# Routed expert rows weighted and added per token in DRAM by accumulating scatters, and the combining stage rewritten around one plain load

## The chip, the core and the metric

The kernel runs on one core of a Trainium2 chip. The core has TensorE (PE, matrix products), VectorE (DVE), ScalarE (ACT), GpSimd (POOL) and SyncE (SP, which issues most transfers here), each with a queue of its own that runs in order, and 16 DMA engines. The engines are ordered by semaphores written by hand. The metric is the device time of one execution in microseconds (us); lower is better.

## The reference

Four sequences of 1024 tokens of 256 features pass through four residual steps. The change touches the second.

```python
x = x + cross_attention(layernorm(x), ctx)           # 16 heads, 77 context rows
x = x + moe(layernorm(x))
x = x + fft_convolution(layernorm(x), ctx)           # a circular filter of 128 taps per feature
x = x + layernorm(x) @ sign(weight).T

def moe(x):
    probs = softmax(x @ router_w + router_b)
    topk_p, topk_i = top_k(probs, 2)
    topk_p = topk_p / topk_p.sum(-1)
    y = 0
    for e in range(8):                               # w1 256x1024, w2 1024x256
        y = y + combine[..., e] * (gelu((x @ w1[e] + b1[e]) * gate[e]) @ w2[e] + b2[e])
    y = y + sigmoid(shared_weight) * (gelu((x @ sw1 + sb1) * sgate) @ sw2 + sb2)
    return layernorm(y) * ln_g + ln_b
```

## The kernel before

It is one program of five stages, one function each: `attend`, `experts`, `combine`, `convolve`, `project`. Each is a block in which every engine runs its own `body(i, b)` for i = 0, 1, 2, ...; a wait such as `wait(pe, x_l, x_l.at(i, 1))` holds the engine until the semaphore has the count of step i. `paired` runs a body in a hardware loop over two steps; `attend` is written out.

`attend` works on 8 groups of 512 tokens. `place` (on DVE) picks the two experts of each token, their weights (`wts`) and the rows that the token gets in `xs_d`, a DRAM table sorted by expert (`slots`). POOL scatters the normalised rows there (`L559`, 64 indirect DMAs), padding rows are zeros. SP loads `xa` (`L468`), the rows of the next group. `keep_others` runs once, in the third step, and writes filter taps and zero rows to DRAM; what SP issues behind it is the next half of the queries (`L443`), their maxima (`L455`) and the next `xa`. In the last group, the tables of tiles are made: `tab[0]` is the expert of each of the MT = 39 tiles of 256 sorted rows, `tab[1]` its first row.

`experts` takes tile by tile. SP loads 256 rows (`e_xr`, two buffers), PE transposes them (`L1286`), ACT and DVE split them in a high and a low half-precision part (`e_xh`, `e_xl`, `L1355`), PE multiplies with `w1` (`L1299` to `L1301`, 48 matmuls), ACT applies GELU (`L1334`), DVE splits again (`L1362`, `L1364`), and PE multiplies with `w2` (`L1313` to `L1315`, 48 matmuls) one tile behind: body(i) on PE is transposes of tile i+1, u of tile i, y of tile i-1. PE reads the expert's number from memory into a register twice a body, `expert(pe, i)` and `expert(pe, i - 1)`, and waits for the sums to be read (`y_d`) before it reuses their bank. DVE's body(i) is `xl` of tile i+1, `gl` of tile i, `yo` of tile i-1 (`L1373`). SP stores `yo` (`e_yo`, two buffers) to `ys_d` (`L1235`). Meanwhile POOL splits the weights of experts 1 to 7 (`L1256`, `L1258`, `L1260`, eight chunks an expert, three instructions a chunk) and of the shared expert (`sw`). Behind the tiles DVE makes `yslots` (where each token's two results lie in `ys_d`), and the shared expert's scales.

`combine` takes 16 groups of 256 tokens. POOL gathers each token's two results from `ys_d` (`L1554`, four indirect DMAs of 128 rows a group), DVE copies their indices first (`L1630`); ACT scales one (`L1587`, `u`), DVE adds the other (`L1646`, `v`), while PE runs the shared expert on the same tokens; DVE adds it (`L1664`), takes statistics, POOL makes the reciprocal deviation (`L1542` to `L1547`), ACT normalises (`L1602`), DVE scales and adds `c_x` (`L1649`, `L1652`; POOL has added the bias to `c_x`, `L1565`), and the third layer norm follows (`L1607`, `L1609`, `L1669`). At the last three steps SP starts to load the filter matrices of `convolve` (`load_toeplitz`, two DMAs of 1 MB a block, four blocks in the ring).

Of the kernel before, what the change touches and what calls it, by code (L numbers as in the profile page):

```python
# [42 lines left out]
NSC = KD * SF // CH + NSF * D // CH  # L43

# [58 lines left out]
def build(nc, a):  # L103
# [19 lines left out]
    dram("xs_d", [ZROW + TR, D])  # L123
    dram("ys_d", [MT * TR, D])
# [12 lines left out]
    keep("slots", [P, NT, 2], I32)  # L137
    keep("wts", [P, NT, 2])
    keep("cnt", [P, E])
    keep("start", [P, E])  # L140
    keep("before", [P, E])
    keep("tab", [1, 2, MT + 1], I32)
    keep("yslots", [P, NT, 2], I32)
# [18 lines left out]
    mid("sgs", [P, 1])  # L162
# [18 lines left out]
def attend(nc, a, sig, names, last, spare, psum, g):  # L181

    (ident, rb, bq, lower, ones, iota8, sgn, kmod, slots, wts, cnt, tab, ws, wf) = (
        g[n] for n in ("ident rb bq lower ones iota8 sgn kmod slots wts cnt tab ws wf").split())
# [34 lines left out]
    h2 = mem("h2", [P, 2, GT, D])  # L219
# [13 lines left out]
    w0 = mem("w0", [P, GT])  # L233
    cum = mem("cum", [P, GT, E])
# [26 lines left out]
    zt = spare("zt", [P, D], F32)  # L261

    MM = MT + 1
    NM = T // TR
    before, start = g["before"], g["start"]
    tables = Memory(nc, g["tables_at"])
    zero = tables("zero", [P, D])
    ends = tables("ends", [1, E], I32)
    tiles = tables("tiles", [P, MM])
# [42 lines left out]
    extra = sig("extra")  # L312
    kx_st = sig("kx_st")
# [47 lines left out]
    cch = sig("cch", 27)  # L361
# [20 lines left out]
    with nc.Block() as block:  # L382
        @block.sync
        def _(sp):
# [21 lines left out]
            sp.dma_start(iota8[:, :], a["iota8"]).then_inc(o_in.sem, 16)  # L406
            sp.wait_ge(kh_done.sem, KD)
# [15 lines left out]
            def keep_others():  # L423
                sp.wait_ge(tw_lo.sem, 1)
                for part in range(2):
                    sp.dma_start(toe_d[part:part + 1, 0:TAPS], twp[0:1, part, 0, TAPS:2 * TAPS]).then_inc(kept_st.sem, 16)
                    sp.dma_start(toe_d[part, TAPS:].rearrange("(k p n) -> p k n", p=P, k=KD), twp[:, part]).then_inc(kept_st.sem, 16)
                sp.dma_start(xs_d[ZROW:ZROW + TR].rearrange("(k p) n -> p k n", p=P),
                             zt.unsqueeze(1).to_broadcast([P, 2, D])).then_inc(kept_st.sem, 16)

            def weights(e):

                if e == 5:
                    sp.wait_ge(extra.sem, 2)
                    sp.wait_ge(kept_st.sem, 5 * 16)
# [21 lines left out]
            def body(i):  # L457
# [27 lines left out]
                if has(c):  # L485
# [3 lines left out]
                    sp.dma_start(h2_d[c * GN:(c + 1) * GN, :].rearrange("(t p) n -> p t n", p=P), h2[:, c % 2]).then_inc(h2_st.sem, 16)  # L489
# [27 lines left out]
            sp.wait_ge(kept_st.sem, 5 * 16)  # L517

        @block.gpsimd
        def _(pool):  # L520
# [30 lines left out]
            def biased(i):  # L551
                wait(pool, xb_ld, xb_ld.at(i, 16))
                if i == 0:
                    pool.wait_ge(o_in.sem, 11 * 16)
# [37 lines left out]
        def _(act):  # L592
# [10 lines left out]
            def body(i):  # L603
                s, c = i + 1, i - 1
                for n in range(NU):
# [5 lines left out]
                    if 0 <= t < GT and has(s + 1):  # L611
                        normalise(s + 1, t)
                    if n == ACT_AT["y1"] and has(c):
# [25 lines left out]
                    if n in (ACT_AT["h2"], ACT_AT["h2"] + 1) and has(c):  # L639
# [6 lines left out]
                        for t in (2 * half, 2 * half + 1):  # L646
                            act.activation(h2[:, c % 2, t], x1[:, c % 2, t], ACT.Identity, bias=nbc[:, t:t + 1], scale=rsc[:, t:t + 1]).then_inc(h_c.sem, 1)
# [26 lines left out]
            for e in range(1, E, 2):  # L674
                end = act.value_load(ends[0:1, e:e + 1], min_val=0, max_val=ZROW - TR)
                act.dma_start(xs_d[bass.ds(end, TR), :].rearrange("(t p) n -> p t n", p=P), zero.unsqueeze(1).to_broadcast([P, TR // P, D])).then_inc(tail.sem, 16)

        @block.vector
        def _(dve):
# [65 lines left out]
            def place(i, n0):  # L745
# [6 lines left out]
                ch(dve.tensor_copy(wts[:, i * GT:(i + 1) * GT, 0], w0[:, :]))  # L752
                ch(dve.tensor_tensor(wts[:, i * GT:(i + 1) * GT, 1], eg[:, :], w0[:, :], ALU.mult))
                wait(dve, pf_d, pf_d.at(i, 1))
                tot = pfs[:, GT * E:].rearrange("p (t e) -> p t e", e=E)
                if i == NG - 1:
                    wait(dve, p_ex, p_ex.at(NG, 0))
                    dve.memset(zero[:, :], 0.0).then_inc(zero_d.sem, 1)
                ch(dve.tensor_copy(cum[:, 0], cnt[:, :]))
                for t in range(1, GT):  # L760
# [16 lines left out]
                for k in range(2):  # L777
                    ch(dve.tensor_copy(slots[:, i * GT:(i + 1) * GT, k], sf[:, k]))
# [29 lines left out]
            def second():  # L808

                dve.wait_ge(o_in.sem, 11 * 16)  # L810
# [3 lines left out]
            def third():  # L814

                dve.wait_ge(sw_in.sem, 2 * 16)
                dve.memset(zt[:, :], 0.0)
                dve.memset(twp[:, :, :, TAPS:], 0.0)
# [70 lines left out]
            for i in range(-1, NG + 2):  # L889
# [5 lines left out]
            ch(dve.tensor_scalar(full[:, :], tiles[:, 0:NM], float(TR), None, ALU.mult))  # L895
# [5 lines left out]
                                 full.unsqueeze(1).to_broadcast([P, E, NM]), ALU.is_gt))  # L901
# [8 lines left out]
            ch(dve.tensor_tensor(past[:, :, :], tiles[0:1].unsqueeze(2).to_broadcast([1, MM, E]),  # L910
                                 held[3][0:1].unsqueeze(1).to_broadcast([1, MM, E]), ALU.is_ge))
            ch(dve.tensor_tensor(before[:, :], held[3][:, :], held[0][:, :], ALU.subtract))
# [8 lines left out]
            ch(dve.tensor_tensor(local[:, :], tiles[0:1], first_of[:, :], ALU.subtract))  # L921
# [10 lines left out]
        def _(pe):  # L932
# [12 lines left out]
            def modulation():  # L945
                pe.wait_ge(vy_done.sem, 2 * B)
                pe.wait_ge(meanb_done.sem, KD * 4)
                pe.wait_ge(o_in.sem, 11 * 16)
# [19 lines left out]
            def attended(i, d):  # L968
# [4 lines left out]
                if (i, d) == (0, 0):  # L973
                    pe.wait_ge(vy_done.sem, 2 * B)
                    pe.wait_ge(o_in.sem, 11 * 16)
# [164 lines left out]
def experts(nc, a, sig, mem, psum, g, done):  # L1140
# [6 lines left out]
    tab, xs_d, slots, yslots, ident = (g[n] for n in ("tab", "xs_d", "slots", "yslots", "ident"))  # L1147
    sw, sgs, b2p, sgst, sgbt = (g[n] for n in ("sw", "sgs", "b2p", "sgst", "sgbt"))
    before, start = g["before"], g["start"]
    NS = NT * 2  # L1150
    shift = mem("shift", [P, E])
    jump = mem("jump", [P, E])
    sf = mem("tb_sf", [P, NS])
    from_e = mem("from_e", [P, NS, E])
    moved = mem("moved", [P, NS])
    to_f = mem("to_f", [P, NS])
    count = MT
    xr = mem("e_xr", [P, 2, TR // P, D])
# [861 lines left out]
```

## Time and profile before

| | us |
|---|---|
| timed runs | 1159.80, 1159.81, 1172.56 |
| median | 1159.81 |
| profiled execution | 1168.3 |
| its span | 1166.5 |
| mean granted TensorE clock | 0.878 of full speed |
| busy: PE, DVE, ACT, POOL | 945.6, 628.6, 511.4, 495.7 |

Of the span, `attend` takes up to about 369, `experts` up to 841, `combine` up to 1042, `convolve` up to 1118, `project` the rest. A granted clock of 1.0 is 2.4 GHz and one of 0.5 is 1.2 GHz. In a timeline each row has the start, the duration, engine, line, operation, output and input, the count of like instructions joined in the row, and in brackets the idle time of the engine just before and what ended it. PE's duration is the time through its pipeline; the distance of two starts says how fast it works.

### The profile page before, as it was taken

How to read it: one execution, taken by the hardware profiler on the slowest of the kernel's cores; microseconds unless marked ns; L12 is line 12 of the kernel's file. 1: busy time of each engine (PE TensorE's matmuls, PEld its weight loads, DVE VectorE, ACT ScalarE, POOL GpSimd, SP SyncE). 2: the span in 40 equal slices, each digit the busy share in tenths (PEclk: the TensorE clock that was granted, in tenths of full speed). 3: DMA queues.
4: the chain of work that ended last, by engine and by line, in shares of the span. 5: the costliest groups of instructions: out<-in, count | busy, mean ns of one | idle time of the engine just before them, and what ended most of it. 6: DMA issues, size and time to landing. Idle time of an engine off the chain costs nothing. (4 is left out here: it accounts for less than half of the span.)

```text
span 1166.5 us, 28084 instructions
## 1 busy us (share of the span) xinstructions
PE 945.6 (81%) x9160; PEld 711.2 (61%) x9161; DVE 628.6 (54%) x1460; ACT 511.4 (44%) x930; POOL 495.7 (42%) x632
## 2 busy tenths in 40 slices
PE   4899989999751899999999999999687678536565
PEld 2355555665541688888888888888565455325444
DVE  3545565536333566666545454445356777743257
ACT  2435554444410434343434343434265666545435
POOL 4033654224435999999400000000077888730034
PEclk9779999769865899999999999999988887757879
DMA  6554567535325311111111111111142323639913
GB/s 178 166 169 143 180 230 236 165 116 176 105 73 193 116 38 54 36 54 36 54 36 54 36 54 37 53 42 40 50 132 82 104 79 106 228 133 393 424 68 116
DMA packets 100058, 139.50 MB, mean 120 GB/s; under 512 B 9885, under 2 KB 86072, under 8 KB 95770
## 3 DMA queue, kind: packets, MB, share of 16 engines
q1 hardware_dynamic: 91714, 119.92, 30.8%
q0 software_dynamic: 6144, 16.79, 4.4%
q10 hardware_dynamic: 2136, 1.97, 0.5%
q8 instruction: 36, 0.59, 0.2%
q14 instruction: 28, 0.23, 0.1%
HBM read 97.93 MB, written 40.71 MB: 119 GB/s over the span
## 5 line engine op out<-in xcount | busy, mean ns | idle before, releaser
L1334 ACT ACTIVATE e_gel<-bank,e_gbt,e_gst 128x256 f32<-128x256 f32 x312 | 159.3, 561 | 70.8 <-PE bank L1301 70.8
L1313 PE MATMUL bank<-ws,e_gh 128*128 x624 | 170.4, 273 | 14.8 <-issue 9.2
L1299 PE MATMUL bank<-e_xh,ws 128*128 128x256 f16 x624 | 172.1, 276 | 0.1
L1300 PE MATMUL bank<-e_xl,ws 128*128 128x256 f16 x624 | 171.8, 275 | 0.0
L1301 PE MATMUL bank<-e_xh,ws 128*128 128x256 f16 x624 | 171.7, 275 | 0.0
L1314 PE MATMUL bank<-ws,e_gh 128*128 x624 | 170.4, 273 | 0.0
L1315 PE MATMUL bank<-ws,e_gl 128*128 x624 | 170.1, 273 | 0.0
L609 ACT ACTIVATE p<-bank 77x512 f32<-77x512 f32 x128 | 75.3, 592 | 142.8 <-PE bank L964 141.1
L559 POOL DMA_INDIRECT xs_d<-h,sc x64 | 63.3, 988 | 142.7 <-DVE sc L779 127.2
L1569 POOL MEMSET c_mhalf<- 128x2 f32 x1 | 0.1, 99 | 274.0 <-POOLq L1221 274.0
L1362 DVE CAST e_gh<-e_gel 128x1024 f16<-128x1024 f32 x78 | 67.9, 870 | 84.2 <-ACT e_gel L1334 84.1
L1326 ACT ACTIVATE e_xh<-bank 128x512 f16<-128x512 f32 x39 | 23.3, 597 | 201.6 <-PE bank L1286 201.6
L1364 DVE TENSOR_TENSOR e_gl<-e_gel,e_gh 128x1024 f16<-128x1024 f32 x78 | 109.6, 1405 | 2.7
L1554 POOL DMA_INDIRECT c_yk<-ys_d,c_ix x64 | 78.9, 1233 | 27.2 <-issue 16.8
L1373 DVE SCALAR_TENSOR_TENSOR e_yo<-bank,e_b 128x256 f32<-128x256 f32 x78 | 29.4, 419 | 103.9 <-PE bank L1315 103.9
L786 DVE TENSOR_REDUCE mx<-bank 128x4 f32<-128x308 f32 x128 | 55.3, 473 | 55.0 <-PE bank L1046 54.1
L1313 PEld LDWEIGHTS bank<-ws,e_gh 128*128 128x128 f16 x624 | 61.0, 98 | 31.9 <-issue 25.3
L1260 POOL TENSOR_TENSOR ws<-e_w,ws 128x512 f16<-128x512 f32 x56 | 73.7, 1316 | 4.7
L1299 PEld LDWEIGHTS bank<-e_xh,ws 128*128 x624 | 61.3, 98 | 18.6 <-issue 7.5
L1777 PE MATMUL bank<-toe,v_hc 128*32 128x128 f16 x1536 | 33.7, 263 | 45.9 <-ACT v_hc L1750 25.0
L1301 PEld LDWEIGHTS bank<-e_xh,ws 128*128 x624 | 61.6, 99 | 7.8
L1314 PEld LDWEIGHTS bank<-ws,e_gh 128*128 128x128 f16 x624 | 61.0, 98 | 8.1
(237 smaller groups left out, 2057.6 us busy)
## 6 DMA issues: line engine op xcount, KB each, us to landing
toe<-toe_d SPq DMA_DIRECT2D x32, 1024.0 KB, 13.8
wf<-in_w SPq DMA_DIRECT2D x16, 1024.0 KB, 8.8
e_xr<-xs_d SPq DMA_DIRECT2D x39, 256.0 KB, 2.7
ys_d<-e_yo SPq DMA_DIRECT2D x39, 256.0 KB, 2.2
q<-qx_d SPq DMA_DIRECT2D x32, 192.0 KB
xa<-in_x SPq DMA_DIRECT2D x8, 512.0 KB, 4.4
qx_d<-qh SPq DMA_DIRECT2D x32, 128.0 KB
x<-in_x SPq DMA_DIRECT2D x8, 512.0 KB, 5.3
```

The lines of the kernel that those rows point to most:

```text
L609: act.activation(p32[:, (i * NU + n) % XB], bank_s[n % 2][0:L, :], ACT.Exp, scale=QK_SCALE / PSC).then_inc(p_ex.sem, 1)
L1260: pool.tensor_tensor(out=parts[:, 1], in0=w64[:, :], in1=parts[:, 0], op=ALU.subtract).then_inc(w_lo.sem, 1)
L1299: pe.matmul(out, wh, xh[:, b, k], start=k == 0, stop=False)
L1300: pe.matmul(out, wh, xl[:, b, k], start=False, stop=False)
L1301: m = pe.matmul(out, wl, xh[:, b, k], start=False, stop=k == KD - 1)
L1313: pe.matmul(out, gh[:, 1 - b, f, at], wh, start=f == 0, stop=False)
L1314: pe.matmul(out, gh[:, 1 - b, f, at], wl, start=False, stop=False)
L1315: m = pe.matmul(out, gl[:, 1 - b, f, at], wh, start=False, stop=f == NF - 1)
L1334: act.activation(gel[:, f // 4, f % 4], bank_u[f // 2 % 2][:, (f % 2) * TR:(f % 2 + 1) * TR], ACT.Gelu, bias=gbt[:, b, f:f + 1], scale=gst ...
L1362: dve.tensor_copy(gh[:, b, part], gel[:, c]).then_inc(g_h.sem, 1)
L1364: dve.tensor_tensor(gl[:, b, part], gel[:, c], gh[:, b, part], ALU.subtract).then_inc(g_l.sem, 1)
L1554: pool.indirect_dma_start(out=yk[:, b, k, t], out_offset=None, in_=g["ys_d"][:, :], in_offset=bass.IndirectOffsetOnAxis(ap=ix[:, b, t, k:k ...
```

## The change

Results are no longer stored sorted and gathered per token. Each row of `xs_d` gets four more columns (DX = 260): the token's number, its first expert, the second weight, and first minus second weight. `weigh` (DVE, in `experts`) makes from them the token numbers `ix` and the weight `wt` of each row of a tile; DVE scales `yo` by `wt`, and POOL adds the rows to `ysum_d` at `ix` with two indirect DMAs (`put`), each put after the one before has landed. `yo` has 8 buffers, `ix` and `wt` 16. `ysum_d` is zeroed by one DMA in `keep_others`. The loops of `experts` and `combine` are written out on every engine. PE keeps the expert's register from one body to the next. In `combine` SP loads the routed sum of a group with one plain DMA (`routed`); `u`, `v`, the index copies and the gathers are gone, the steps behind the sum are one group later, groups run with the last block of tokens first, and `load_toeplitz` is called at i = 2, 5, 8, 11.

```diff
@@ attend, SP
                 sp.dma_start(xs_d[ZROW:ZROW + TR].rearrange("(k p) n -> p k n", p=P), padr[:, :, :]).then_inc(kept_st.sem, 16)
+                sp.dma_start(g["ysum_d"].rearrange("(k p) n -> p k n", p=P), zt.unsqueeze(1).to_broadcast([P, NT + TR // P, D])).then_inc(kept_st.sem, 16)
@@ attend, DVE, place
-                ch(dve.tensor_copy(wts[:, i * GT:(i + 1) * GT, 0], w0[:, :]))
-                ch(dve.tensor_tensor(wts[:, i * GT:(i + 1) * GT, 1], eg[:, :], w0[:, :], ALU.mult))
+                ch(dve.tensor_tensor(w1[:, :], eg[:, :], w0[:, :], ALU.mult))
+                ch(dve.tensor_copy(h2[:, i % 2, :, D], tok[:, i * GT:(i + 1) * GT]))
+                ch(dve.tensor_copy(h2[:, i % 2, :, D + 1], tif[:, :, 0]))
...
+                ch(dve.tensor_copy(h2[:, i % 2, :, D + 2], w1[:, :]))
+                ch(dve.tensor_tensor(h2[:, i % 2, :, D + 3], w0[:, :], w1[:, :], ALU.subtract))
@@ experts, SP
                 wait(sp, t_ps, t_ps.at(i, -1), True)
+                wait(sp, tail, tail.at(i - 1, 0))
...
-                if exists(i - 1, count):
-                    wait(sp, y_d, y_d.at(i - 1, TR // P), True)
-                    sp.dma_start(g["ys_d"][bass.ds((i - 1) * TR, TR), :].rearrange("(t p) n -> p t n", p=P), yo[:, 1 - b]).then_inc(y_st[1 - b].sem, 16)
@@ experts, POOL
+            def put(i):
+                wait(pool, y_f, y_f.at(i, TR // P))
+                wait(pool, acc, acc.at(i, 0))
+                for t in range(TR // P):
+                    pool.indirect_dma_start(out=g["ysum_d"][:, :], out_offset=bass.IndirectOffsetOnAxis(ap=ix[:, i % RI, t:t + 1], axis=0),
+                                            in_=yo[:, i % RY, t], in_offset=None, compute_op=ALU.add).then_inc(acc.sem, 16)
...
                 pool.sem_inc(w_in.sem, 1)
-            for n in range(NSC):
-                pool.wait_ge(w_ld.sem, 6 * 16)
-                split((E - 1) * NCK + n, g["swf"][:, n], sw[:, n])
+                put(e - 1)
+            pool.wait_ge(w_ld.sem, 5 * 16)
+            for i in range(E - 1, count):
+                put(i)
+                if 0 <= i - count // 2 < NSC:
+                    n = i - count // 2
+                    split((E - 1) * NCK + n, g["swf"][:, n], sw[:, n])
@@ experts, PE
-                    e = expert(pe, i)
+                    e = chosen[i] = expert(pe, i)
...
-                    e = expert(pe, i - 1)
+                    e = chosen.pop(i - 1)
@@ experts, DVE, behind xl of tile i+1, and at yo of tile i-1
+                    weigh(i + 1, 1 - b, e)
...
-                    wait(dve, y_st[1 - b], y_st[1 - b].at((i - 1) // 2, 0))
+                    r = (i - 1) % RY
+                    wait(dve, acc, acc.at(i - 1 - RY, 16 * TR // P))
...
+                    for t in range(TR // P):
+                        wait(dve, y_d, y_d.at(i - 1, t + 1))
+                        dve.tensor_scalar(yo[:, r, t], yo[:, r, t], wt[:, (i - 1) % RI, t:t + 1], None, ALU.mult).then_inc(y_f.sem, 1)
@@ combine, SP
+            def routed(i, b):
+                wait(sp, y_d, y_d.at(i - 1, 0), True)
+                sp.dma_start(yk[:, b], rows(g["ysum_d"][0:T], i, b)).then_inc(yk_ld[b].sem, 16)
...
-                if isinstance(i, int) and count - RING < i <= count:
-                    load_toeplitz(sp, g, i - (count - RING + 1))
+                if i > 0 and i % 3 == 2 and i // 3 < RING:
+                    load_toeplitz(sp, g, i // 3)
```

Three places show how the queues stand. SP in `attend`, at `keep_others`; before:

```order
L427 DMA toe_d<-twp 128x2x256
L428 DMA xs_d<-zt 128x2x256
L443 DMA q_98<-qx_d 48x8x256 [waits s_ps]
L443 DMA q_98<-qx_d 48x8x256
L455 DMA q_98<-mx_d 1x8x256 [waits m_st1]
L455 DMA q_98<-mx_d 1x8x256
L468 DMA xa<-in_x 128x4x256 [waits t_a]
```

and now:

```order
L436 DMA toe_d<-twp 128x2x256
L437 DMA xs_d<-padr 128x2x260
L438 DMA ysum_d<-zt 128x34x256
L452 DMA q_94<-qx_d 48x8x256 [waits s_ps]
L452 DMA q_94<-qx_d 48x8x256
L464 DMA q_94<-mx_d 1x8x256 [waits m_st1]
L464 DMA q_94<-mx_d 1x8x256
L477 DMA xa<-in_x 128x4x256 [waits t_a]
```

The write of 34 rows a partition stands ahead of the queries and of `xa`. PE in `experts`, from the last u matmul of tile i to the first y matmuls of tile i-1; before:

```order
L1301 MATMUL bank<-e_xh,ws 128x256
L1219 TENSOR_LOAD tab
L1219 ISA x2
L1313 ISA [waits e_g_l]
L1313 MATMUL bank<-ws,e_gh 128x256
```

and now:

```order
L1328 MATMUL bank<-e_xh,ws 128x256
L1340 ISA [waits e_g_l,e_y_d]
L1340 MATMUL bank<-ws,e_gh 128x256
L1341 ISA
L1341 MATMUL bank<-ws,e_gh 128x256
```

The read of `tab` is gone there. POOL in `experts`, at the end of one expert's splits; before, the splits of the next expert followed at once, now a put stands between:

```order
L1269 TENSOR_SCALAR e_w_5299<-wf 128x512 [waits e_w_lo]
L1271 TENSOR_SCALAR ws<-e_w_5299 128x512 [waits e_w_64]
L1273 TENSOR_TENSOR ws<-e_w_5299,ws 128x512 [waits e_w_hi]
L1280 DMA ysum_d<-e_yo,e_ix 4352x256 [waits e_w_lo,e_y_f]
L1280 DMA ysum_d<-e_yo,e_ix 4352x256
L1269 TENSOR_SCALAR e_w_5299<-wf 128x512 [waits e_w_lo]
```

Seven such pairs stand so, one behind each expert's splits, and the puts of tiles 7 to 38 follow. The wait on `e_acc` comes with the second pair.

## Rows read from the trace of the kernel before

**Rows 1.** Windows by stage: busy time (count) of each engine, granted clock, DMA share.
```profile
374.00:836.00 462.00, 440.60 (x3896) 375.49 (x3896) 250.83 (x352) 183.90 (x353) 177.10 (x175) 0.99 0.16 52
...
848.00:1000.00 152.00, 114.09 (x801) 82.30 (x801) 109.73 (x234) 95.82 (x175) 121.39 (x165) 0.83 0.34 103
```

**Rows 2.** PE's timeline in the experts: start, duration, line, count, idle before.
```profile
541.24 0.60 PE L1286 MATMUL bank<-ident,e_xr 128*128 128x128 f32 x4
541.67 0.27 PE L1299 MATMUL bank<-e_xh,ws 128*128 128x256 f16 x1
...
604.72 0.27 PE L1301 MATMUL bank<-e_xh,ws 128*128 128x256 f16 x1
605.48 0.28 PE L1313 MATMUL bank<-ws,e_gh 128*128 x1 [0.49 <-DVE e_gl L1364]
...
616.37 0.27 PE L1301 MATMUL bank<-e_xh,ws 128*128 128x256 f16 x1
616.95 0.28 PE L1313 MATMUL bank<-ws,e_gh 128*128 x1 [0.30 <-issue]
```

**Rows 3.** DVE's timeline in combine, one group of 256 tokens.
```profile
984.28 1.23 DVE L1658 TENSOR_TENSOR c_gl<-c_gel,c_gh 128x1024 f16<-128x1024 f32 x1
985.42 0.87 DVE L1664 SCALAR_TENSOR_TENSOR c_y<-bank,sgs,c_v 128x256 f32<-128x256 f32 x2
...
987.96 0.68 DVE L1636 TENSOR_TENSOR c_xl<-bank,c_xh 128x512 f16<-128x512 f32 x1
...
991.71 0.69 DVE L1649 TENSOR_TENSOR c_z<-c_z,c_lng 128x512 f32<-128x512 f32 x1
992.50 1.73 DVE L1652 TENSOR_TENSOR x<-c_z,c_x 128x512 f32<-128x512 f32 x1
...
995.15 1.21 DVE L1658 TENSOR_TENSOR c_gl<-c_gel,c_gh 128x1024 f16<-128x1024 f32 x1
```

**Rows 4.** SP's timeline in attention, the first load of `xa` behind `keep_others`.
```profile
146.45 0.44 SPq L468 DMA_DIRECT2D xa<-in_x  x1
```

**Rows 5.** A window of 2 us at the end of attention.
```profile
360.00:362.00 2.00, 0.00 (x0) 0.00 (x0) 0.00 (x0) 0.00 (x0) 1.48 (x2) 0.50 1.00 333
```

**Rows 6.** DVE's timeline at the same place.
```profile
151.77 1.41 DVE L682 BATCH_NORM_STATS2 sta<-xa 128x6 f32<-128x256 f32 x4 [1.54 <-DMA xa<-in_x]
```

**Rows 7.** PE's timeline, there and at the third and fourth tile of the experts.
```profile
154.08 1.99 PE L1018 MATMUL bank<-wo,y 128*128 128x256 f32 x8 [1.03 <-DVE y L696]
...
388.47 1.11 PE L1286 MATMUL bank<-ident,e_xr 128*128 128x128 f32 x4 [5.12 <-DMA e_xr<-xs_d]
...
402.31 0.60 PE L1286 MATMUL bank<-ident,e_xr 128*128 128x128 f32 x4
```

**Rows 8.** POOL's timeline: the end of the first expert's splits, the first shared one.
```profile
391.69 1.16 POOL L1260 TENSOR_TENSOR ws<-e_w,ws 128x512 f16<-128x512 f32 x1
...
553.70 0.62 POOL L1256 TENSOR_SCALAR e_w<-swf 128x512 f32<-128x512 f32 x1 [0.26 <-POOL ws L1260]
```

**Rows 9.** SP's timeline in the experts: stores of tiles 0, 14, 38, next stage.
```profile
403.40 0.40 SPq L1235 DMA_DIRECT2D ys_d<-e_yo  x1
...
565.88 0.40 SPq L1235 DMA_DIRECT2D ys_d<-e_yo  x1
...
836.53 0.37 SPq L1235 DMA_DIRECT2D ys_d<-e_yo  x1
840.94 0.37 SPq L1530 DMA_DIRECT2D c_lng<-in_lng  x1
```

**Rows 10.** POOL's timeline: last scatter of attention, first work of the experts.
```profile
362.74 0.96 POOL L559 DMA_INDIRECT xs_d<-h,sc  x1 [0.30 <-issue]
369.25 0.10 POOL L1262 MEMSET e_w<- 128x1 f32 x1 [5.55 <-POOLq L382]
```

**Rows 11.** Page, part 6: DMA issues, KB each, median us to landing.
```profile
ys_d<-e_yo SPq DMA_DIRECT2D x39, 256.0 KB, 2.2
```

**Rows 12.** POOL's timeline in combine: a gather.
```profile
984.50 1.82 POOL L1554 DMA_INDIRECT c_yk<-ys_d,c_ix  x1 [0.30 <-issue]
```

More of the change, by code:

```diff
@@ L261, in attend @@
     zt = spare("zt", [P, D], F32)
+    padr = spare("padr", [P, TR // P, DX])
+    sh = spare("sh", [P, 1])
+    she = spare("she", [P, 1])
+    she1 = spare("she1", [P, 1])
+    sgm = spare("sgm", [P, 1])
     MM = MT + 1
     NM = T // TR
-    before, start = g["before"], g["start"]
+    start = g["start"]
     tables = Memory(nc, g["tables_at"])
-    zero = tables("zero", [P, D])
+    pad = tables("pad", [P, TR // P, DX])
     ends = tables("ends", [1, E], I32)
-    tiles = tables("tiles", [P, MM])
+    tiles = tables("tiles", [P, MM + NM])
     full = tables("full", [P, NM])
@@ L1140, in experts @@
 def experts(nc, a, sig, mem, psum, g, done):
[L1147 to L1156, printed above, removed]
+    tab, xs_d, iota8, ident = (g[n] for n in ("tab", "xs_d", "iota8", "ident"))
+    sw, b2p, sgst, sgbt = (g[n] for n in ("sw", "b2p", "sgst", "sgbt"))
     count = MT
-    xr = mem("e_xr", [P, 2, TR // P, D])
+    xr = mem("e_xr", [P, 2, TR // P, DX])
     xh = mem("e_xh", [P, 2, KD, TR], F16)
@@ L1204, in experts @@
     y_d = sig("e_y_d", TR // P)
-    y_st = [sig(f"e_y_st{b}", 16) for b in range(2)]
+    y_f = sig("e_y_f", TR // P)
+    acc = sig("e_acc", 16 * TR // P)
+    tail = sig("e_tail", 5)
     w_64 = sig("e_w_64", 1)
@@ L1316, in body @@
                     m.then_inc(y_ps.sem, 1)
-            paired(pe, count, body)
+            for i in range(-1, count + 1):
+                body(i, i % 2)
         @block.scalar
@@ L1482, in combine @@
     x_ld = [sig(f"c_x_ld{b}", 16) for b in range(2)]
[L1483 to L1486 removed]
+    yk_ld = [sig(f"c_yk_ld{b}", 16) for b in range(2)]
     y_d = sig("c_y_d", G2)
@@ L1532, in _ @@
             load(0, 0)
-            paired(sp, count, body, 5)
+            for i in range(-1, count + 1):
+                body(i, i % 2)
             sp.wait_ge(c_ld.sem, 32)
@@ L1571, in _ @@
             pool.wait_ge(c_ld.sem, 32)
-            paired(pool, count, body, 5, 3)
+            for i in range(-1, count + 5):
+                body(i, i % 2)
         @block.scalar
@@ L1625, in stats, with wrap @@
                     dve.bn_aggr(mv[k][:, t], st[k][:, t]).then_inc(mvs[k].sem, 1)
-            def index(i, b):
-                wait(dve, yk_ld[b], yk_ld[b].at(i // 2, 0))
-                dve.tensor_copy(ix[:, b], tokens(slots, i, b)).then_inc(ix_d.sem, 1)
+            def wrap(h, done):
+                wait(dve, done, done.at(1, 1))
+                dve.tensor_copy(h[:, 0:B], h[:, NT:NT + B]).then_inc(wrap_d.sem, 1)
             def body(i, b):
+                if exists(i - 2, count):
+                    wait(dve, y_ps, y_ps.at(i - 2, 1))
+                    wait(dve, z_d, z_d.at(i - 3, 0))
+                    wait(dve, yk_ld[b], yk_ld[b].at(i // 2, 0))
+                    for t in range(G2):
+                        dve.scalar_tensor_tensor(ysum[:, b, t], bank_y[b][t][:, 0:D], sgs[:, 0:1], yk[:, b, t], ALU.mult, ALU.add).then_inc(y_d.sem, 1)
+                    wait(dve, y_d, y_d.at(i - 2, G2))
+                    stats(0, i - 2, lambda t: ysum[:, b, t])
                 if exists(i + 1, count):
@@ L1710, in body @@
                     m.then_inc(y_ps.sem, 1)
-            paired(pe, count, body, 5)
+            for i in range(-1, count + 5):
+                body(i, i % 2)
 def convolve(nc, a, sig, mem, psum, g):
```

274 lines of the change are left out of this document (122 added, 152 removed).

## The prediction

> **What bounds the kernel now.** I read the windows by stage first, then the timelines of the engines in the two stages that the change rewrites. In the experts TensorE is busy for 440.6 of 462 us at a granted clock of 0.99, so there only what stands in PE's queue counts [rows 1]. Within a tile its matmuls start 0.11 us apart, with one exception: between the last L1301 and the first L1313 the starts lie 0.76 us apart in odd tiles and 0.58 in even ones (four tiles looked at, one of each shown) [rows 2]. After the transposes L1286 the first L1299 starts 0.43 us later, which is what four transposes take, so there is no hole there [rows 2]. The DVE result named as the releaser belongs to the next tile and is not what L1313 needs: its wait is for the tile before, and in the even tile nobody is named. In combine no engine is full: in the window of 152 us DVE has 109.7, PE 114.1, POOL 121.4 [rows 1], and one group of 256 tokens takes 10.87 us from one L1658 to the next [rows 3]. POOL's share is mostly the four indirect gathers of a group, and DVE stands until they have landed. The profiled execution took 1168.3 us (span 1166.5), the median of the runs is 1159.81. The sum is made on the first and carried over as a difference.
>
> **Attention: the zeroing of `ysum_d`.** It is one DMA of 4352 rows of 1 KB, 4.46 MB, on SP's queue, right ahead of the loads of queries and of `xa` (L468, issued at 146.45 [rows 4]). At the 333 GB/s of the saturated window [rows 5] that is 13.4 us. DVE already waits 1.54 us for `xa`, whose statistics start at 151.77 [rows 6], and PE waits 1.03 us for a DVE result behind them (L1018 at 154.08 [rows 7]), so there is next to no cover. Some of the 13.4 us runs in the time that `xa` needs anyway; I take 10.3 us late for both engines. A stall costs a little more than itself, since PE comes back at half clock: after the 5.12 us at 388.47 the next tile took 13.84 us (to 402.31), 2.3 more than a usual one [rows 7]. Together **+12.6**, with ends of 6 (a part is caught up, as PE has holes elsewhere) and 18. The padding rows, the four added columns in `place`, and 1040 instead of 1024 bytes per scattered row in the saturated tail come to **+1.2** (0 to 4).
>
> **The experts on PE.** The second read of the expert's number ahead of the y matmuls (a `TENSOR_LOAD` and two ISA instructions between L1301 and L1313) goes. Why the same read shows no hole behind the transposes: there the sequencer runs ahead of a full queue, while ahead of L1313 it has just been held by its wait for the GELUs. Without it the first L1313 should start 0.1 to 0.2 us after the last L1301, so 0.4 to 0.6 us are saved in each of 38 tiles: 0.48 x 38 = **-18** (-13 to -22). The Trainium skill ("DMA: Bandwidth & Descriptors", Latency and other measured facts) gives about 600 ns as the floor of a `tensor_load`; by that figure it would be an estimated 23 us, and the trace's holes less the usual spacing, 0.47 and 0.65 us, stand on both sides of it. DVE's added work (five two-element operations and two scalings of 256 elements a tile, about 2 us) lies in a queue that is busy for 250.8 of 462 us [rows 1] and costs nothing by itself.
>
> **The experts on POOL: the ring of eight.** Here I expect a new wait. `put(e-1)` stands on POOL behind the eight splits of expert e, and only seven puts are issued until all splits are done. Now the splits of the first of them end at 392.85 (391.69 + 1.16) and those of the seventh at 553.4, ahead of the first shared one at 553.70 [rows 8]: 26.8 us an expert. In the changed kernel POOL then waits for tile 0's output, about 403.9 (its store now goes at 403.40 [rows 9], and a scaling is added), and each put adds two issues of 0.96 + 0.30 us, as the scatters show [rows 10], 2.6 with some allowance: put(0) ends at 406.5, and six rounds of 26.8 + 2.6 later, about 583, put(6) does. DVE stands still for part of that time, so splits run faster; I take 579, and 2.2 us more until it has landed, as the output store needed [rows 11]: 581. `yo` of tile 14 goes into the slot of tile 6 and so waits for that. PE has the tile's y ready at 565.1 now (its store goes at 565.88 [rows 9]), 558.4 after 14 tiles of 0.48 less. So DVE stands for over 20 us, between `gl` of tile 15 and `xl` of tile 17. PE runs on through one more tile (11.1 us and a bit, to 571.4), and stands until `xl` is made, some 2.4 us after the landing: 12 us. Tile 13 waits for put(5) in the same way, too shortly to stop PE for more than 2. With 1.5 for the late `gl` behind it and 2.3 for the clock [rows 7] this is **+18**. A put then takes about 4.8 us with its landing, under the 11.1 of a tile, so the lag is gone after one or two tiles. Ends: 6, when splits run at the 2.65 us that they show undisturbed, and 30, when each issue takes 1.82 us, as a gather beside DVE's work did [rows 12].
> The Trainium skill ("SBUF — State Buffer", Who interferes with whom) says that a cast or `tensor_scalar` of DVE in its two-port mode blocks GpSimd, descriptor generation included; the change adds two such scalings a tile in experts. The 1.82 us issue fits, since the one of 1.82 ran beside DVE's L1658 and L1664; if all puts took that, the sum would be 12 higher.
>
> **End of the experts.** Now the last store is issued at 836.53 and combine's first DMA at 840.94 [rows 9]. After: the scaling, then two indirect issues and their landing on POOL. From the last scatter of attention to POOL's next work it was 6.5 us (362.74 to 369.25 [rows 10]), and one more issue stands ahead. **+4** (2 to 7).
>
> **Combine.** From the rows: DVE now has between two L1658 the y sum with its statistics, the h3 remainder and `xl` (985.42 to 988.64: 3.22), the routed sum, z, x2 and its statistics, and L1658 (1.2) [rows 3]. The index copy, `v` and, on ACT, `u` go, and the waits for the gathers. What stays is 3.22 + 3.44 (991.71 to 995.15) + 1.14 = 7.8 us a group, of which 1.73 is an x2 that ran beside POOL's add; undisturbed it takes about 0.7. The chain outside DVE is longer than that by a little: SP issues load(i+3) only after x2(i-2), and PE transposes it in the next group. I take **8.2** (7.8 to 9.3). 15 intervals now 163.1 (15 x 10.87), after 15 x 8.2 = 123.0, less 6 since the first three groups have fewer late steps. `load_toeplitz` now lies between the loads of groups 2, 5, 8, 11 and the next: 2.1 MB each, 6.3 us at 333 GB/s [rows 5], of which I take 4.9 as late, 4 x 4.9 = 19.6 (0 to 25). The drain loses the wrap copies and `v`: -4.5. 123.0 - 6 + 19.6 - 163.1 - 4.5 = **-31** (-15 to -52). The later stages have four Toeplitz blocks loaded at their start before and after, and stay.
>
> **Sum.** 12.6 + 1.2 - 18 + 18 + 4 - 31 = -13.2. On 1168.3 that is 1155, on the median of 1159.81 it is **1147 us**. A measurement of this kernel can tell about 2%, 23 us, from no change.
>
> **Rivals.**
> *The ring holds* (chance 0.15): puts and splits run fast enough that put(6) has landed before 571, or POOL is not held by tile 0. Then the +18 goes: 1129. Against it: 26.8 us an expert is a mean over six experts, and the puts only add to it.
> *The loads of SP's queue stay hidden* (0.17): the zeroing delays DVE by half of what I take and the Toeplitz loads are read between groups. Then 6 and 15 to 20 us go: about 1124. For it: DMA is busy for only 0.34 of combine [rows 1]. Against: a 256 KB load behind about 4 MB stopped PE for 5.12 us at 388.47 [rows 7].
> *Combine doesn't shorten as DVE's sum says* (0.20): the chain of load, transpose and `xl` through a ring with one more transfer sets 9.5 to 10.5 us a group, as PE at a clock of 0.83 has 114 of 152 us of work there [rows 1]. 15 x 1.8 = 27 more: 1174, still no change by the 2%.
> *The accumulating puts are slow* (0.08), the slower side: each reads and writes 256 KB of DRAM and waits for the one before. From the point at which a put with its landing takes more than the 11.1 us of a tile, every tile from 14 on costs the difference, and the ring turns PE's bound into POOL's. At 14 us: 24 x 2.9 = 70 more, 1217; it crosses +2% at 12.6. The nearest row, the plain scatter at some 4.8 us with its landing [rows 10, 11], speaks against it; that it reads the destination too is not in any row.
> The forecast itself has 0.40.
>
> **Chances and range.** The forecast's own spread is about 15 us to each side, so a fifth of it falls below 1136.6: faster by over 2% 0.08 + 0.12 + 0.14 = 0.34; within 2% (to 1183) 0.56; slower 0.10. The range from 1115 to 1178 takes in the first three rivals and leaves out the fourth and both gains together.
>
> **What would show it.** Right: DVE idle about 15 us before `yo` of tile 14, released by a put, PE idle near 12 at the same place and nowhere else in the tiles; L1340 starting under 0.2 us after L1328; DVE idle about 10 us at the `xa` behind the zeroing; POOL nearly idle in combine, a group of about 8 us and four of about 13. Wrong: a hole ahead of L1340 that stays (then the wait or the fetch of instructions written out made it, and 18 us are missing), puts of over 11 us, or groups of over 9.5.

## The result: 1.0196 times the time before, outside the range

The changed kernel takes 1184.84 us (median of 4 runs, 1179.25 to 1188.70), the kernel before in the same sessions 1164.14: a ratio of 1.0196, 95% interval 1.0144 to 1.0249. It is slower beyond the noise; whether by more than 2% stays open. Forecast were 1147, between 1115 and 1178. The profiled execution took 1182.25 us, span 1180.4, clock 0.855 (before: 1168.3, 1166.5, 0.878).

Three events cut each profile into four stages: POOL's first instruction of the experts, SP's first DMA of combine, ACT's first copy for the convolution. In this table and below the stages are those of one profiled execution, the median and ratio those of the timed runs (before = 1). The profiles of `toe_act` and `one_read` are of executions slower than most of their kernels', so of these two only experts and combine are compared.

| kernel | attention | experts | combine | rest | median us | ratio (95%) |
|---|---|---|---|---|---|---|
| before | 369.2 | 471.7 | 201.7 | 123.9 | 1164.14 | |
| changed | 394.1 | 486.6 | 176.3 | 123.4 | 1184.84 | 1.0196 (1.0144 to 1.0249) |
| difference | +24.9 | +14.9 | -25.4 | -0.5 | | |

**Experts and combine by windows**, the changed kernel (columns as in [rows 1]; DVE is the third pair, POOL the fifth):

```profile
394.00:880.00 486.00, 440.38 (x3900) 383.60 (x3900) 323.49 (x633) 183.57 (x353) 303.20 (x259) 0.95 0.29 53
880.00:1057.00 177.00, 118.90 (x896) 89.62 (x896) 107.45 (x245) 99.49 (x178) 82.04 (x145) 0.81 0.36 121
```

**The y matmuls** of the changed kernel, PE's timeline, the last of `w1` and the first of `w2`, which answers to [rows 2]:

```profile
669.33 0.27 PE L1328 MATMUL bank<-e_xh,ws 128*128 128x256 f16 x1
669.44 0.27 PE L1340 MATMUL bank<-ws,e_gh 128*128 x1
```

0.11 us lie between them where it was 0.58 or 0.76. From the fourth tile on, and outside two places, the tiles are 11.06 us apart (before 11.58).

**The ring of eight output buffers.** POOL's timeline (put(6), then put(7)), DVE's, then PE's, changed kernel, the place that [rows 8, 9] pointed to:

```profile
609.19 1.57 POOL L1280 DMA_INDIRECT ysum_d<-e_yo,e_ix  x1 [0.84 <-POOL ws L1273]
611.07 1.57 POOL L1280 DMA_INDIRECT ysum_d<-e_yo,e_ix  x1 [0.30 <-issue]
615.56 1.55 POOL L1280 DMA_INDIRECT ysum_d<-e_yo,e_ix  x1 [2.92 <-DMA ysum_d<-e_yo,e_ix]
```

```profile
587.13 0.76 DVE L1424 SCALAR_TENSOR_TENSOR e_yo<-bank,e_b 128x256 f32<-128x256 f32 x2 [16.22 <-DMA ysum_d<-e_yo,e_ix]
...
590.04 0.68 DVE L1404 TENSOR_TENSOR e_xl<-bank,e_xh 128x512 f16<-128x512 f32 x1
...
615.00 0.76 DVE L1424 SCALAR_TENSOR_TENSOR e_yo<-bank,e_b 128x256 f32<-128x256 f32 x2 [16.98 <-DMA ysum_d<-e_yo,e_ix]
...
616.75 0.69 DVE L1404 TENSOR_TENSOR e_xl<-bank,e_xh 128x512 f16<-128x512 f32 x1
```

```profile
591.05 0.39 PE L1326 MATMUL bank<-e_xh,ws 128*128 128x256 f16 x1 [9.45 <-DVE e_xl L1404]
...
617.78 0.39 PE L1326 MATMUL bank<-e_xh,ws 128*128 128x256 f16 x1 [13.16 <-DVE e_xl L1404]
```

DVE stands 16.2 and 17.0 us, each time until a put has landed, and PE 9.45 and 13.16 us until DVE has made `xl`. From transposes to transposes these two tiles took 23.01 and 26.43 us: 27.3 more than two usual ones. The page's group of puts:

```profile
L1280 POOL DMA_INDIRECT ysum_d<-e_yo,e_ix x78 | 126.3, 1619 | 162.1 <-DVE e_yo L1429 97.5
```

An issue takes 1.55 us at the least and 1.62 on average, where a scatter took 0.96 [rows 10]; from issue to landing it is 3.8 us in the median (2.2 for the store, [rows 11]).

**Attention at the zeroing.** SP's, DVE's and PE's timelines, changed kernel, answering to [rows 4, 6, 7]:

```profile
136.80 0.50 SPq L438 DMA_DIRECT2D ysum_d<-zt  x1
137.34 11.70 SPq L452 DMA_DIRECT2D q<-qx_d  x2
149.09 2.12 SPq L464 DMA_DIRECT2D q<-mx_d  x2
151.25 0.44 SPq L477 DMA_DIRECT2D xa<-in_x  x1
```

```profile
157.91 1.41 DVE L694 BATCH_NORM_STATS2 sta<-xa 128x6 f32<-128x256 f32 x4 [10.23 <-DMA xa<-in_x]
```

```profile
160.22 3.78 PE L1041 MATMUL bank<-wo,y 128*128 128x256 f32 x8 [9.70 <-DVE y L708]
```

The two loads of queries behind the zeroing take SP 11.70 us to issue, so what follows isn't only served late, it is issued late. DVE waits 10.23 us for `xa` (1.54 before), PE 9.70 for DVE (1.03).

**Combine.** DVE's timeline, three intervals of the changed kernel, answering to [rows 3], and SP's and PE's at the long one:

```profile
943.32 1.23 DVE L1672 TENSOR_TENSOR c_gl<-c_gel,c_gh 128x1024 f16<-128x1024 f32 x1 [0.64 <-ACT c_gh L1615]
...
959.65 1.23 DVE L1672 TENSOR_TENSOR c_gl<-c_gel,c_gh 128x1024 f16<-128x1024 f32 x1 [2.32 <-ACT c_gh L1615]
...
966.59 1.22 DVE L1672 TENSOR_TENSOR c_gl<-c_gel,c_gh 128x1024 f16<-128x1024 f32 x1
...
974.26 1.22 DVE L1672 TENSOR_TENSOR c_gl<-c_gel,c_gh 128x1024 f16<-128x1024 f32 x1 [0.63 <-ACT c_gh L1615]
```

```profile
940.88 0.36 SPq L1542 DMA_DIRECT2D c_x<-x_d  x1
941.28 0.95 SPq L1450 DMA_DIRECT2D toe<-toe_d  x2
942.27 0.43 SPq L1538 DMA_DIRECT2D c_xr<-h_d  x1
```

```profile
951.88 1.11 PE L1692 MATMUL bank<-ident,c_xr 128*128 128x128 f32 x4 [7.69 <-DMA c_xr<-h_d]
```

The intervals are 16.3, 6.9 and 7.7 us, in turn. In the long one SP issues the two Toeplitz loads at 941.28, the next group's rows right behind at 942.27, and PE gets these rows at 951.88, 9.6 us after their issue, having stood 7.69.

### The profile page after: what moved, and what is told of

The parts are those of the page before. It is cut to its first block and busy times, and to the rows that moved or that the text cites. A ratio compares the mean times of both kernels' runs of the same rounds, so it can differ in the third digit from the quotient of the medians.

```text
span 1180.4 us, 26713 instructions
## 1 busy us (share of the span) xinstructions
PE 948.5 (80%) x9160; PEld 725.5 (61%) x9160; DVE 671.7 (57%) x1686; ACT 492.7 (42%) x896; POOL 553.2 (47%) x646
## 5 line engine op out<-in xcount | busy, mean ns | idle before, releaser
L1280 POOL DMA_INDIRECT ysum_d<-e_yo,e_ix x78 | 126.3, 1619 | 162.1 <-DVE e_yo L1429 97.5
L1412 DVE CAST e_gh<-e_gel 128x1024 f16<-128x1024 f32 x78 | 65.1, 834 | 32.7 <-ACT e_gel L1362 32.5
L1273 POOL TENSOR_TENSOR ws<-e_w,ws 128x512 f16<-128x512 f32 x56 | 76.2, 1362 | 4.7
L1327 PEld LDWEIGHTS bank<-e_xl,ws 128*128 x624 | 62.2, 100 | 6.9
```

Source lines behind the costliest of these rows:

```text
L1273: pool.tensor_tensor(out=parts[:, 1], in0=w64[:, :], in1=parts[:, 0], op=ALU.subtract).then_inc(w_lo.sem, 1)
L1280: pool.indirect_dma_start(out=g["ysum_d"][:, :], out_offset=bass.IndirectOffsetOnAxis(ap=ix[:, i % RI, t:t + 1], axis=0), in_=yo[:, i % RY ...
L1327: pe.matmul(out, wh, xl[:, b, k], start=False, stop=False)
L1412: dve.tensor_copy(gh[:, b, part], gel[:, c]).then_inc(g_h.sem, 1)
```

## The experiments

**1. The zeroing alone.** `z_only` is the kernel before with this line, at the same place, and a table for it that nothing reads.

```diff
+                sp.dma_start(g["ysum_d"].rearrange("(k p) n -> p k n", p=P), zt.unsqueeze(1).to_broadcast([P, NT + TR // P, D])).then_inc(kept_st.sem, 16)
```

> The kernel before with one thing added: the DMA that writes 4352 rows of zeros to a table that nobody reads, at the same place of SP's queue. Theory A (the zeroing alone makes attention late, by the wait for xa and the lower clock behind it): attention ends 12 to 25 us later, the whole is 1172 to 1185 us. Rival (the 25 us by which attention ended later in the changed kernel come from the wider rows, the added columns and the padding, or from a clock that falls differently in each program): under 8 us, below 1168.

Measured: 1189.51 us, ratio 1.0194 (1.0137 to 1.0251). Attention 393.0 (+23.8), the other stages as before (470.7, 201.4, 123.7). The zeroing alone costs as much as the whole change. The stage lies in what theory A expected, the whole above its 1172 to 1185. PE's wait there, and the 35 us behind it beside the like stretch of the kernel before (windows; the third column from the end is the granted clock):

```profile
171.26 3.78 PE L1020 MATMUL bank<-wo,y 128*128 128x256 f32 x8 [13.09 <-DVE y L698]
```

```profile
170.00:205.00 35.00, 32.87 (x230) 18.43 (x231) 14.59 (x50) 12.72 (x26) 11.26 (x15) 0.55 0.41 138
```

```profile
155.00:190.00 35.00, 33.09 (x345) 20.00 (x348) 21.67 (x79) 18.67 (x36) 17.09 (x22) 1.00 0.73 241
```

and the same stretch of `zero_late`, which comes below and has no such wait:

```profile
155.00:190.00 35.00, 33.13 (x272) 20.59 (x271) 15.41 (x56) 15.85 (x31) 12.26 (x17) 0.71 0.52 166
```

The wait is 13.09 us, 12 more than before. Behind it PE has work for 32.9 of 35 us, as before, but at 0.55 of its clock and not at 1.00, and gets through 230 matmuls, not 345. But 1.00 and 0.55 are the ends of a wide spread: the clock there is 0.71 in `zero_late`, and 0.74 in the 35 us behind the wait of the changed kernel. That the zeroing makes attention longer is shown; how much of it is the clock is taken up in experiment 6.

**2. The zeroing elsewhere.** `zero_late` moves it behind the experts' fourth load, with a zero tile of its own; `zero_behind` leaves it in attention, but behind `xa`, the residual rows and the weights of the next step.

```diff
@@ zero_late: experts, SP
                 body(i, i % 2)
+                if i == 1:
+                    sp.wait_ge(zt_d.sem, 1)
+                    sp.dma_start(g["ysum_d"]..., zt...).then_inc(z_st.sem, 16)
@@ put
+                if i == 0:
+                    pool.wait_ge(z_st.sem, 16)
@@ zero_behind: attend, SP, behind weights(i)
+                    if i == 3:
+                        sp.dma_start(g["ysum_d"]..., zt...).then_inc(kept_st.sem, 16)
```

> The changed kernel with the zeroing moved out of attention, behind SP's load of the fourth tile in the experts, and the first put waiting for it. Theory A (the zeroing costs 12 to 25 us in attention and next to nothing where the DMA engines are idle): 1160 to 1172 us, attention ends at 370 to 380. Rival (attention's delay is of another origin): 1180 us or more, attention ends at about 390.

> The changed kernel with the zeroing DMA one step later in SP's queue of attention, behind the loads of xa, the residual rows and the weights, and not ahead of the queries and xa. Theory A1 (what costs is that xa and the queries stand behind 4.46 MB in one ring): most of the cost goes, attention ends at 365 to 382 us, the whole 8 to 20 us below the changed kernel. Rival A2 (the cost is the bytes: attention's DMA engines have no room for 13 us more, wherever it stands): attention still ends above 388.

Measured: `zero_late` 1160.19 us, ratio 0.9955 (0.9888 to 1.0022), attention 364.6, experts 489.2 (2.6 more). `zero_behind` 1161.98 us, ratio 0.9981 (0.9947 to 1.0016), attention 369.0. Both take back 23 to 25 us of the 1184.84 (18 to 20 of the 1180.19 that the changed kernel took when it ran again, below). For `zero_late` attention ended before the 370 to 380 that I had expected. The bytes are the same in `zero_behind` and cost nothing that shows: rival A2 is out, and it is the place in the ring that costs. The wider rows, the padding and the columns are in both, whose attention is no longer than before: my +1.2 for them is not to be seen.

**3. The ring.** `two_puts` issues a put behind every four splits; `ring9` has nine output buffers.

```diff
@@ two_puts: experts, POOL
                 for n in range(NCK):
                     split((e - 1) * NCK + n, wf[:, e, n], ws[:, e, n])
+                    if n == NCK // 2 - 1 and e > 1:
+                        put(2 * e - 4)
                 wait(pool, w_lo, e * NCK)
                 pool.sem_inc(w_in.sem, 1)
-                put(e - 1)
+                if e > 1:
+                    put(2 * e - 3)
...
-            for i in range(E - 1, count):
+            for i in range(2 * (E - 1) - 2, count):
@@ ring9
-RY = 8
+RY = 9
```

> The changed kernel with a put behind every four splits from the second expert on (12 puts among the splits of seven experts) and not one behind every eight (7 puts). Theory B (POOL's lag in the ring of eight output buffers stops PE at tiles 14 and 15, for 27 us in all): both stops go, the tiles are 11.06 us apart throughout, the whole 24 to 28 us faster than the changed kernel, 1157 to 1161. Rival (the stop is one of bandwidth or of the accumulating DMA itself): it stays or moves to another tile, under 10 us gained.

> The changed kernel with nine output buffers and not eight (ten do not fit). Theory B (the stops at tiles 14 and 15, 27 us together, are POOL's lag of seven puts behind fourteen tiles): a tile's 11.06 us more of lag is allowed, so one stop is left, of 15 to 17 us, one tile later; the whole about 11 us faster than the changed kernel. Rival (something else holds PE there, such as a weight that comes late): both stops stay.

Measured: `two_puts` 1143.20 us, ratio 0.9787 (0.9721 to 0.9852), experts 458.8 us (27.8 less), all tiles behind the third 11.06 us apart. With twelve puts among the splits and not seven, POOL keeps up. The whole is 41.6 us under 1184.84, where I had expected 24 to 28: the experts gave their 27.8, and attention, in which nothing was edited, took 376.1 us in this profile and not 394.1. `ring9`: 1168.96 us, ratio 0.9972 (0.9928 to 1.0015), experts 478.6 (8.0 less). PE's two stops there:

```profile
595.15 0.39 PE L1326 MATMUL bank<-e_xh,ws 128*128 128x256 f16 x1 [2.34 <-DVE e_xl L1404]
...
620.56 0.39 PE L1326 MATMUL bank<-e_xh,ws 128*128 128x256 f16 x1 [11.29 <-DVE e_xl L1404]
```

Each comes one tile later than with eight buffers, and they cost 5.4 and 13.9 us, 19.3 together. I had expected one stop of 15 to 17; the lag is a little longer than one buffer more takes in. Both stops stay, but each one tile later, which the lag explains and a weight that comes late doesn't. Both runs speak for theory B.

**4. The Toeplitz loads.** `toe_late` has them at i = 13 to 16 as before, `toe_act` where the change has them, but issued by ACT into its own queue.

```diff
@@ toe_late: combine, SP
-                if i > 0 and i % 3 == 2 and i // 3 < RING:
-                    load_toeplitz(sp, g, i // 3)
+                if count - RING < i <= count:
+                    load_toeplitz(sp, g, i - (count - RING + 1))
@@ toe_act: combine, ACT
                 body(i, i % 2)
+                if i > 0 and i % 3 == 2 and i // 3 < RING:
+                    load_toeplitz(act, g, i // 3)
```

> The changed kernel with the four Toeplitz loads at the last three steps of combine, as before, and not spread over it. Theory C (each 2 MB load ahead of the rows of the next group stops PE for 5 us and makes the half clock behind it): combine is 18 to 28 us shorter, 1157 to 1167 us. Rival (the time comes back, since the loads then stand ahead of the last groups or the convolution waits for them): under 8 us.

> The changed kernel with the four Toeplitz loads at the same steps of combine, but issued by ACT into a queue of its own and not by SP. Theory C1 (the loads cost because the next group's rows stand behind 2 MB in SP's ring): the long groups of 16 us come down to 9 to 11, combine is 12 to 22 us shorter than 176.3. Rival C2 (they cost because 2 MB occupy all 16 DMA engines for 5 us, whichever queue they come from): combine stays within 5 us of 176.3.

Measured: `toe_late` 1154.99 us (expected 1157 to 1167), ratio 0.9885 (0.9815 to 0.9955), combine 150.5 us, the rest 122.0. `toe_act` 1164.17, ratio 0.9909 (0.9851 to 0.9966), combine 163.9. PE's waits for the rows of a group (total, times, longest; the first wait of some 18 us is in each), for the changed kernel, `toe_late` and `toe_act`:

```profile
PE bank L1692 <- DMA c_xr<-h_d: 50.8, 8, 18.0
```

```profile
PE bank L1692 <- DMA c_xr<-h_d: 32.0, 12, 17.9
```

```profile
PE bank L1692 <- DMA c_xr<-h_d: 40.0, 8, 18.2
```

Late loads cost nothing at the end: the time doesn't come back. On another queue half of the loss goes (12.4 of 25.8 us). The four long intervals are 11.3, 16.0, 12.5 and 12.5 us there, not 9 to 11 as C1 expected. I read it so: the rows are no longer behind the 2 MB, but share the DMA engines with them, so that C1 and C2 hold in part; that sharing is the other half isn't shown by itself.

**5. Which half of PE's edit.** `written_out` is the kernel before with the experts' loops written out on four engines; `one_read` keeps the register besides.

```diff
-            paired(pe, count, body)
+            for i in range(-1, count + 1):
+                body(i, i % 2)
@@ one_read besides
-                    e = expert(pe, i)
+                    e = chosen[i] = expert(pe, i)
...
-                    e = expert(pe, i - 1)
+                    e = chosen.pop(i - 1)
```

> The kernel before with the loops of the experts written out on SP, PE, ACT and DVE, and PE still reading the expert's number twice a tile. Theory D (the hole ahead of the y matmuls is the read): the holes stay at 0.58 and 0.76 us, tiles stay 11.5 to 11.6 us apart, the whole within 5 us of before. Rival (the hole comes from the waits whose counts are computed in registers, and from the loop's branch): tiles come down to 11.1, the whole 15 to 20 us faster.

> As the one before, and PE keeps the register of the expert from one tile to the next, so that only one read a tile is left. Theory D: tiles 11.06 us apart, the whole 17 to 22 us faster than before. Rival: no change against the one with two reads.

Measured: `written_out` 1163.80 us, ratio 1.0005 (0.9960 to 1.0049), experts 470.7; `one_read` 1146.86, ratio 0.9859 (0.9817 to 0.9901), experts 452.1. The place of [rows 2] in each:

```profile
603.34 0.27 PE L1302 MATMUL bank<-e_xh,ws 128*128 128x256 f16 x1
603.96 0.28 PE L1314 MATMUL bank<-ws,e_gh 128*128 x1 [0.35 <-DVE e_gl L1367]
```

```profile
613.45 0.27 PE L1304 MATMUL bank<-e_xh,ws 128*128 128x256 f16 x1
613.56 0.27 PE L1316 MATMUL bank<-ws,e_gh 128*128 x1
```

Written out, the hole stays (0.62 us); without the read it is gone, and the stage is 18.6 us shorter. Theory D holds, and writing the loops out costs nothing that shows.

**6. The same two kernels once more**, for the length of attention.

> The kernel before once more, for the length of attention. Theory E (TensorE's clock falls to its lower level behind some of the short waits of attention and not behind others, in a way that differs from execution to execution): attention's 369.2 us of the first profile come out at another value, anywhere in 365 to 390, with the same number of operations. Rival (the stage's length is fixed by the program): 368 to 370.

> The changed kernel once more, for the same. Theory E: attention, 394.1 us in the first profile, is anywhere in 375 to 395; experts and combine are the same to a microsecond (486.6 and 176.3). Rival: 393 to 395.

Measured: `before_again` 1167.45 us, ratio 1.0016 (0.9969 to 1.0063), attention 367.4 (369.2 in the first profile); `after_again` 1180.19 us, ratio 1.0136 (1.0091 to 1.0180), attention 383.9 (394.1), experts 488.3, combine 176.4 (the experts were to be within a microsecond of 486.6). With the zeroing ahead of `xa`, the same attention took 376.1 (`two_puts`), 380.9 (`toe_late`), 383.9, 394.1 and 394.3 us (`ring9`), and 393.0 in `z_only`; without it 364.6 (`zero_late`), 365.2 (`all_three`), 367.4, 368.7 (`written_out`) and 369.2. The means are 387.0 and 367.0, so the zeroing costs 20 us on the mean. The timed runs say the same: the twelve of the changed kernel lie between 1173.97 and 1188.96, the fourteen of `zero_late` and `zero_behind` between 1154.51 and 1166.52.

The 20 us fall into two parts. PE comes out of its wait at 163.2 us on the mean of the six profiles with the zeroing, and is at the same instruction at 153.7 on the mean of the five without: 9.4 us. From there to the end of attention it takes 217.3 to 233.9 us, and 211.3 to 215.2 without: 10.6 on the mean. The second part doesn't follow the length of the wait. The two profiles of the changed attention that took 394 us have the shortest wait (9.70 and 9.80 us), the three of 376 to 384 have 13.73 to 14.34. The wait of `after_again`:

```profile
165.78 3.78 PE L1041 MATMUL bank<-wo,y 128*128 128x256 f32 x8 [14.34 <-DVE y L708]
```

What goes with the length is the clock over the stage: 0.83 and 0.82 (`two_puts`, `toe_late`), 0.80 (`after_again`), 0.77 (the changed kernel's first profile, `ring9`, `z_only`), and 0.81 to 0.83 in the five without the zeroing. But a low clock isn't the mark of the zeroing either: `one_read`, which hasn't got it, took 387.1 us at 0.77 in its one profile. So theory E holds, that attention's length differs from execution to execution with the clock. That the wait itself lowers the clock behind it is likely, as all six took longer from the wait's end on than the five, and not shown. The rows of `before_again`, of `one_read`, of `after_again` and of the changed kernel's first profile:

```profile
0.00:367.00 367.00, 298.54 (x2572) 182.24 (x2573) 180.25 (x667) 148.20 (x285) 146.67 (x177) 0.83 0.52 162
```

```profile
0.00:387.00 387.00, 320.81 (x2572) 194.81 (x2572) 178.38 (x666) 148.45 (x285) 146.25 (x177) 0.77 0.49 154
```

```profile
0.00:383.00 383.00, 300.19 (x2572) 182.10 (x2572) 183.11 (x680) 148.64 (x286) 146.37 (x177) 0.80 0.55 168
```

```profile
0.00:394.00 394.00, 316.82 (x2572) 193.51 (x2572) 183.26 (x680) 148.28 (x286) 146.11 (x177) 0.77 0.52 163
```

**7. All three repairs together.** `all_three` is the changed kernel with the edits of `zero_late`, `two_puts` and `toe_late`.

> The changed kernel with three repairs: the zeroing behind the experts' fourth load, a put behind every four splits, the Toeplitz loads at the end of combine. If they add: attention 365 to 375 us, experts 460, combine 150, the rest 123, so 1098 to 1110 us. If they overlap or one takes what another gives (the first put must wait for the zeroing, or the convolution for the filters): over 1120.

Measured: 1104.41 us (1100.92 to 1107.72), ratio 0.9507 (0.9463 to 0.9552): the fastest version here. Stages 365.2, 460.5, 150.8, 122.6, as expected stage by stage: they add.

## Why the prediction was wrong, point by point

The sum was -13.2 on the profiled execution, and +13.9 was measured. Every term had its sign right. Three prices that the change pays were each put too low: the zeroing, the ring and the Toeplitz loads, by 11.1, 9.3 and 6.2 us. Together they are 26.6 of the 27.1 us missed.

| term | forecast | measured | by |
|---|---|---|---|
| zeroing in attention, with columns | +13.8 | +24.9; mean of the profiles with and without +20 | stages, `z_only`, `zero_late` |
| second read of the expert | -18 | -19.2 | 37 tiles x 0.52; `one_read` -18.6 |
| ring of eight | +18 | +27.3 | the two stops; `two_puts` -27.8 |
| end of the experts | +4 | +6.7 | 840.52 to 880.68, before 807.52 to 840.94 |
| combine without the Toeplitz loads | -50.6 | -51.2 | `toe_late`, 150.5 for 201.7 |
| Toeplitz loads | +19.6 | +25.8 | changed less `toe_late` |

*The zeroing.* The place was right: SP's ring, no cover, DVE and then PE standing. The direct wait was forecast at 10.3 us and came out at 8.7 more than before in the changed kernel's first profile, 12 in `z_only` and 13 when the changed kernel ran again. What failed is the step "A stall costs a little more than itself", with 2.3 us for the clock, taken from the one stop at 388.47. Behind the wait attention took 10.6 us more on the mean of six profiles, and 18.7 in the changed kernel's first. Some 5 of the +24.9 are the chance of that execution, as the mean is +20. The upper end, 18 and 4 for the columns, was too low for +24.9. I had put the rival that the loads of SP's queue stay hidden at 0.17; the runs showed the opposite.

*The ring.* The waiting tile, the engine order and the release were as forecast; the lag was 9 us longer. What failed is the price of a put: I took an issue of an accumulating DMA from the plain scatter (0.96 us) with some allowance, 2.6 us a put; it was 1.6 us each, 3.4 to 3.8 a put. Put(0) ended 37.6 us into the stage, as forecast (37.3), and from there put(6) took 181 us more, not 172: some 6 of these 9 us are the puts, the rest splits that did not run as much faster as I had allowed. The landing itself was as forecast: 3.8 us from the start of the last issue are some 2.3 from its end, where I had added 2.2. And I had said that tile 13 stops PE for no more than 2 us: it was 11.9. The gathers of the same trace, 1.23 us on the mean, would have been nearer for an issue beside a busy DVE than the scatter at a quiet place. The Trainium skill ("SBUF — State Buffer", Who interferes with whom) names DVE's `tensor_scalar`, in its two-port mode, as a blocker of GpSimd, and the other way round. The trace agrees, on DVE's side: a pair of scalings in `all_three` beside POOL's splits took 1.71 us, the pair of the next tile, with POOL idle, 0.61.

```profile
587.50 1.71 DVE L1439 TENSOR_SCALAR e_yo<-e_yo,e_wt 128x256 f32<-128x256 f32 x2
...
598.56 0.61 DVE L1439 TENSOR_SCALAR e_yo<-e_yo,e_wt 128x256 f32<-128x256 f32 x2
```

But the shortest issue of all 78 was 1.55 us, so most of the longer issue isn't this. Nor did the gather of 1.82 us bear on it: L1658 and L1664, beside which it ran, are no scalings or casts [rows 3, 12].

*The Toeplitz loads.* One costs 6.4 us (25.8 by four) and not 4.9. By the intervals it is 6.8: a long one of 16.3 us and two of 6.9 and 7.7 stand where three of about 8.05 would. What failed is the step "of which I take 4.9 as late": I had subtracted 1.4 us from the transfer's 6.3 as covered, and there is no cover.

*Combine* was forecast right: from the fourth on `toe_late` shows intervals of 7.9 to 8.4 us, forecast 8.2 (the last is 7.1), with -50.6 for the stage without the Toeplitz loads against -51.2. *The read* was right in place and size, and experiment 5 shows that it is the read. Why the same read makes no hole behind the transposes was argued and not tried. *The later stages* are as before. *The rivals*: none occurred. The slow puts came part of the way (6.3 to 7.2 us from put to put, while they were behind), under the 11.06 of a tile. The share of the chances on slower by over 2%, 0.10, was small for a sum of three prices each read at its quiet end; the measured ratio lies at that limit.

`all_three` in windows, for [rows 1]: PE 437.8 of 460 us in the experts, a clock of 0.91 in combine.

```profile
365.00:825.00 460.00, 437.77 (x3900) 382.42 (x3900) 327.36 (x634) 184.01 (x353) 311.01 (x259) 0.97 0.33 65
826.00:976.00 150.00, 110.29 (x896) 84.03 (x896) 114.91 (x242) 98.54 (x177) 85.59 (x144) 0.91 0.42 143
```

## What to carry to other kernels

A large transfer that nobody waits for still needs a place: put it in a ring behind everything that an engine will wait for in the next 15 us, or where the ring is empty; the same 4.46 MB cost 20 us ahead of a 512 KB load and nothing behind it. When work is moved to an engine that already has a long list, count the backlog in units of the ring that couples it: seven puts behind fourteen tiles needed more than nine buffers, and interleaving cured it without memory. And price a stall of TensorE by several profiles of the same stage: one profile put this one at 24.9 us, six at 20, and the wait is only about half of it.

## What the hardware showed that I had not expected

- The same attention code took between 376.1 and 394.3 us in five profiles with the long wait, and the granted clock over the stage went from 0.83 to 0.77 with it; the longest had the shortest waits. Without the zeroing five took 364.6 to 369.2, and `one_read` 387.1 at 0.77. What decides the clock was not tried further.
- An accumulating indirect DMA of 128 rows of 1 KB takes POOL 1.55 us or more to issue, a plain scatter of the same size 0.96; from issue to landing it takes 3.6 to 5.6 us.
- With 4.46 MB ahead of them, two loads of queries that issue in 1.3 to 2.1 us in the kernel before took SP 11.7 us to issue (10.9 to 11.7 in the profiles with the zeroing there): what stands ahead in the queue holds the issuing engine as well.
- The register read ahead of the y matmuls cost PE 0.5 us a tile (11.58 us a tile with it, 11.06 without), and the same read behind the transposes nothing that shows [rows 2].
